# Both ends of a graph attention kernel rearranged, and VectorE's long two-byte sort operations each issued as two of half the length

### What does this kernel compute?

```python
def gnn(embeds, qW, kW, vW, rows, cols):          # rows = src, cols = dst
    q = (embeds[rows] @ qW).reshape(e, HEADS, dh)
    k = (embeds[cols] @ kW).reshape(e, HEADS, dh)
    v = (embeds[cols] @ vW).reshape(e, HEADS, dh)
    exp_s = jnp.exp(jnp.clip(jnp.einsum('ehd,ehd->eh', q, k), -10.0, 10.0))
    norms = segment_sum(exp_s, rows, num_segments=nvar)[rows]
    w = exp_s / (norms + 1e-08)
    return embeds + segment_sum(w[:, :, None] * v, rows, num_segments=nvar).reshape(nvar, d)

x = layernorm(x + gnn(x, qW, kW, vW, src, dst))
```

### What does the change do?

- Start: `src` is loaded in two parts, the first group's columns first; x is loaded four chunks ahead instead of two; some constants are made in `count(0)` instead of before the first `mark`; the first projection goes behind the last `tally` of the first group.
- `unit`: the three operations of 125x1280 two-byte elements (`lhs_1`, `lhs_a`, `lhs_b`) are each issued as two of 125x640. `select`: its products and sums of 7 blocks are each issued as one of 4 and one of 3 blocks.
- Last iterations: the table reads of block numbers are done an iteration earlier, and VectorE's order there is changed.
- End: GpSimd does the division alone; `bn_stats` on VectorE replaces mean, centring, square and its sum; ScalarE applies scale and shift in one operation for each block, after one square root for every two chunks; VectorE writes the last three blocks.

```diff
-        project_after = {"mark0": (0,), "count": (1,), ...}
+        project_after = {f"tally{len(ROUNDS[0]) - 1}": (0,), "count": (1,), ...}
...
-            sp.dma_start(src_i[:, :], src.rearrange("(p c) -> p c", c=EC)).then_inc(s_src, 16)
+            sp.dma_start(src_i[:, 0:GC[0]], src_rows[:, 0:GC[0]]).then_inc(s_src[0], 16)
...
+            sp.dma_start(src_i[:, GC[0]:EC], src_rows[:, GC[0]:EC]).then_inc(s_src[1], 16)
...
             def select(g, i):
...
-                link(nc.vector.tensor_tensor(to..., steps[:, bs, :]..., kb[:, bs, 1:K + 1]..., ALU.mult))
+                for a, b in ((0, 4), (4, n)):
+                    to, bs = pl[:, first + a:first + b, :], slice(n * i + a, n * i + b)
+                    last = nc.vector.tensor_tensor(to..., steps[:, bs, :]..., kb[:, bs, 1:K + 1]..., ALU.mult)
+                link(last)
                 if i:
-                    link(nc.vector.tensor_tensor(pl[:, 0:n, :], pl[:, 0:n, :], pl[:, n:2 * n, :], ALU.add))
+                    for a, b in ((0, 4), (4, n)):
+                        last = nc.vector.tensor_tensor(pl[:, a:b, :], pl[:, a:b, :], pl[:, n + a:n + b, :], ALU.add)
+                    link(last)
...
+            HALVES = (slice(0, P // 2), slice(P // 2, P))
             def unit(g, v, vm, between=lambda i: None):
...
-                nc.vector.tensor_tensor(lhs_1[:, vm, :, :], iota_s[0:EP, :, :], spread(pos_p),
-                                        ALU.is_equal).then_inc(s_one_lhs, 1)
+                for q in HALVES:
+                    last = nc.vector.tensor_tensor(lhs_1[:, vm, q, :], iota_s[0:EP, q, :], spread(pos_p)[:, q, :],
+                                                   ALU.is_equal)
+                last.then_inc(s_one_lhs, 1)
                 between(0)
                 dve.wait_ge(s_one_lhs, v + 1)
-                nc.vector.tensor_tensor(lhs_a[:, vm, :, :], lhs_1[:, vm, :, :], spread(pay_a), ALU.mult)
+                for q in HALVES:
+                    nc.vector.tensor_tensor(lhs_a[:, vm, q, :], lhs_1[:, vm, q, :], spread(pay_a)[:, q, :], ALU.mult)
                 between(1)
-                nc.vector.tensor_tensor(lhs_b[:, vm, :, :], lhs_1[:, vm, :, :], spread(pay_b),
-                                        ALU.mult).then_inc(s_lhs, 1)
+                for q in HALVES:
+                    last = nc.vector.tensor_tensor(lhs_b[:, vm, q, :], lhs_1[:, vm, q, :], spread(pay_b)[:, q, :],
+                                                   ALU.mult)
+                last.then_inc(s_lhs, 1)
...
             def tiles(m, mm, sorts):       # VectorE
...
+                if isinstance(m, int) and m >= NBT - 1:
+                    if there(m - 1):
+                        coming[m - 1] = blocks_of(mybir.EngineType.DVE, m - 1)
+                    if there(m - 2):
+                        blks = coming[m - 2]
+                        dve.wait_ge(s_res, m - 2 + 1)
+                    if m < NBT:
+                        weigh()
+                    for u in range(U):
+                        add_up(u)
+                    if m >= NBT:
+                        weigh()
+                    multiply()
+                    reduce()
+                    clip()
+                    return
...
+                for n in range(i * PC, (i + 1) * PC):                      # VectorE, each chunk of the end
+                    last = nc.vector.bn_stats(stats[:, n, :], acc[:, n, 0:D])
...
+                        last = nc.scalar.activation(yout[i][:, k, :], acc[:, n, 0:D], ACT.Identity,
+                                                    scale=inv[:, n:n + 1], bias=shift[:, n:n + 1])
```

More of the change, by code:

```diff
@@ L95, in rank @@
                     + [f"sel{i}" for i in range(7)] + ["table", "tree", "own"])
-        project_after = {"mark0": (0,), "count": (1,), "base0": (2, 3), "sel0": (4,), "table": (5, 6)}
+        project_after = {f"tally{len(ROUNDS[0]) - 1}": (0,), "count": (1,), "base0": (2, 3), "sel0": (4,), "table": (5, 6)}
         for name in rank(0):
@@ L242, in gnn @@
         den = sb("den", [P, NB, HEADS], f32)
[L243 to L246, removed]
+        stats = sb("stats", [P, NB, 6], f32)
+        both = sb("both", [P, NB], f32)
+        apart = sb("apart", [P, NB], f32)
+        var = sb("var", [P, NB], f32)
+        std = sb("std", [P, NB], f32)
+        inv = sb("inv", [P, NB], f32)
+        shift = sb("shift", [P, NB], f32)
         kv_m = kv[:, :, :, :].rearrange("p r u d -> p (r u d)")
@@ L252, in gnn @@
         stg = kv_m[:, 0:3 * 3 * CH].rearrange("p (i b d) -> p i b d", i=3, d=3 * D)
-        xc = acc_m[:, 0:2 * CH].rearrange("p (i b d) -> p i b d", i=2, d=D)
-        xT = [acc_m[0:D, 2 * CH + i * PC * P:2 * CH + (i + 1) * PC * P].rearrange("p (b n) -> p b n", n=P)
+        xc = acc_m[:, 0:4 * CH].rearrange("p (i b d) -> p i b d", i=4, d=D)
+        xT = [acc_m[0:D, 4 * CH + i * PC * P:4 * CH + (i + 1) * PC * P].rearrange("p (b n) -> p b n", n=P)
               for i in range(2)]
@@ L261, in gnn @@
         xe = end_bufs(steps_m[:, 0:2 * NPC * CH].bitcast(f32), 0)
-        cent = [acc[:, i * PC:(i + 1) * PC, 0:D] for i in range(NPC)]
         yout = end_bufs(kv_m, 0)
-        sq = [kv_m[:, i * CH:(i + 1) * CH].rearrange("p (b d) -> p b d", d=D) for i in (NPC, NPC + 1, NPC + 2)]
+        PAIRS = [(0, 2), (2, 4), (4, 6), (6, NPC)]
         ps_a = pb("ps_a", [P, 512], f32)
@@ L271, in gnn @@
         ps_p = ps_r + ps_t
-        s_x = [sem("s_x0"), sem("s_x1")]
+        s_x = [sem(f"s_x{i}") for i in range(4)]
         s_xe = [sem(f"s_xe{i}") for i in range(NPC)]
         s_two = sem("s_two")
-        s_sum = sem("s_sum")
-        s_mean = sem("s_mean")
-        s_vsum = sem("s_vsum")
         s_xl = sem("s_xl")
         s_w = sem("s_w")
-        s_src = sem("s_src")
+        s_src = [sem("s_src0"), sem("s_src1")]
         s_dst = sem("s_dst")
@@ L336, in gnn @@
         s_y = sem("s_y")
+        s_ylast = sem("s_ylast")
+        s_bn = sem("s_bn")
         s_out = sem("s_out")
@@ L410, in _ @@
             load_x(1, xc[:, 1], s_x[1])
+            sp.dma_start(src_i[:, GC[0]:EC], src_rows[:, GC[0]:EC]).then_inc(s_src[1], 16)
             sp.dma_start(dst_i[:, :], dst.rearrange("(p c) -> p c", c=EC)).then_inc(s_dst, 16)
+            for i in (2, 3):
+                load_x(i, xc[:, i], s_x[i])
             sp.wait_ge(s_xpad, 1)
@@ L417, in _ @@
             for i in range(NPC):
-                if i + 2 < NPC:
+                if i + 4 < NPC:
                     sp.wait_ge(s_xt, 2 * i + 2)
-                    load_x(i + 2, xc[:, i % 2], s_x[i % 2])
+                    load_x(i + 4, xc[:, i % 4], s_x[i % 4])
                 sp.wait_ge(s_prjc, PC * (i + 1))
@@ L433, in _ @@
                 else:
+                    sp.wait_ge(s_ylast, 1)
                     sp.dma_start(out[i * PC * P:(NB - 1) * P, :].rearrange("(b p) d -> p b d", p=P),
@@ L469, in _ @@
                         ).then_inc(s_kv[nm], 16)
-            pool.wait_ge(s_den, 1)
             pool.wait_ge(s_bin, V0[G])
[L473 to L483, removed]
+            for i in range(NPC):
+                pool.wait_ge(s_den, 1 if i == 0 else 2)
+                y = acc[:, i * PC:(i + 1) * PC, 0:D].rearrange("p b (h d) -> p b h d", h=HEADS)
+                nc.gpsimd.tensor_tensor(y, y, den[:, i * PC:(i + 1) * PC, :].unsqueeze(3)
+                                        .to_broadcast([P, PC, HEADS, DH]), ALU.mult).then_inc(s_div, 1)
         @block.tensor
@@ L488, in transpose_x @@
             def transpose_x(i):
-                pe.wait_ge(s_x[i % 2], 16 * (i // 2 + 1))
+                pe.wait_ge(s_x[i % 4], 16 * (i // 4 + 1))
                 if i == 0:
@@ L731, in _ @@
             act.wait_ge(s_wv, NBT)
[L732 to L745, removed]
+            for j, (a, b) in enumerate(PAIRS):
+                act.wait_ge(s_var, j + 1)
+                nc.scalar.activation(std[:, a * PC:b * PC], var[:, a * PC:b * PC], ACT.Sqrt).then_inc(s_std, 1)
+                act.wait_ge(s_inv, j + 1)
+                for i in range(a, b):
+                    for k in range(PC if i < NPC - 1 else 4):
+                        n = i * PC + k
+                        last = nc.scalar.activation(yout[i][:, k, :], acc[:, n, 0:D], ACT.Identity,
+                                                    scale=inv[:, n:n + 1], bias=shift[:, n:n + 1])
                     last.then_inc(s_y, 1)
@@ L770, in _ @@
                                        iota_f[:, 0:P].unsqueeze(2).to_broadcast([P, P, SU])))
[L771 to L779, removed]
             dve.wait_ge(s_const, 1)
@@ L794, in mark @@
                 if i == 0:
-                    if g == 0:
-                        dve.wait_ge(s_src, 16)
+                    if g < 2:
+                        dve.wait_ge(s_src[g], 16)
                     link(nc.vector.tensor_scalar(t, s, 7, None, ALU.logical_shift_right))
@@ L831, in pair, with constants @@
                                                      ALU.add))
+            def constants():
```

(166 more changed lines are left out.)

6 lines of the change are left out of this document (3 added, 3 removed).

### What did one profiled run look like?

One profiled execution on the slowest core, in us unless ns is written; L12 is line 12 of the kernel. 1 busy time (PEld: TensorE's weight loads), 2 busy tenths in 40 slices (PEclk: granted clock), 3 DMA queues, 4 the chain that ended last, 5 costly groups with the idle time before them and its releaser, 6 DMA issues.

```text
span 1574.3 us, 23400 instructions
## 1 busy us (share of the span) xinstructions
PE 1043.3 (66%) x6502; PEld 930.8 (59%) x6503; DVE 1022.2 (65%) x2846; ACT 669.8 (43%) x1464; POOL 944.0 (60%) x911
## 2 busy tenths in 40 slices
PE   6881577766778766788876666877666646566560
PEld 5661476755667656667665655766556645565550
DVE  8973977668867578877746776775544544444456
ACT  4750376612578522477741224775222212222225
POOL 1107277756677656767766676776566656666625
PEclk9995588856689766699876566888655666656565
DMA  4202022222222222222222222222322222222202
GB/s 131 78 0 75 21 64 69 65 56 59 59 66 66 64 61 58 64 64 63 63 68 59 63 69 67 65 63 78 107 68 68 62 60 67 63 68 64 66 26 61
DMA packets 68299, 100.64 MB, mean 64 GB/s; under 512 B 33522, under 2 KB 53874, under 8 KB 68204
## 3 DMA queue, kind: packets, MB, share of 16 engines
q0 software_dynamic: 42240, 86.56, 20.3%
q1 hardware_dynamic: 25964, 12.94, 2.8%
HBM read 92.23 MB, written 7.22 MB: 63 GB/s over the span
## 4 chain that ended last, share of the span: by engine, by line
PE 22%; another core or an unknown queue 22%; DVE 19%; ACT 17%; issue 15%; DVEq 2%; ACTq 1%; DMA 0%; POOL 0%
ACT steps_m L672 10%; PE ps_q L608 8%; PE ps_r L620 6%; ACT oneh L723 3%; DVE acc L1031 3%; ACT onehT L717 3%; PE ps_b L594 2%; PE ps_a L594 2%; PE ps_t L629 2%; DVEq L392 2%; DVE steps_m L800 2%; DVE place_m L940 2%; DVE prod L1039 1%; DVE place_m L944 1%
## 5 line engine op out<-in xcount | busy, mean ns | idle before, releaser
L466 POOL DMA_INDIRECT kv<-kv_table,dst_s x880 | 908.6, 1033 | 543.0 <-issue 492.7
L608 PE MATMUL ps_q<-qt,onehT 128*128 x1760 | 342.2, 364 | 303.3 <-ACT onehT L717 279.3
L608 PEld LDWEIGHTS ps_q<-qt,onehT 128*128 128x128 f32 x1760 | 311.9, 269 | 335.4 <-issue 334.0
L620 PE MATMUL ps_r<-wv,oneh 128*128 128x100 f32 x1760 | 333.5, 358 | 74.3 <-DVE wv L1046 49.0
L620 PEld LDWEIGHTS ps_r<-wv,oneh 128*128 128x128 f32 x1760 | 314.6, 271 | 80.7 <-DVE wv L1046 49.0
L717 ACT ACTIVATE onehT<-ps_t 128x640 f32<-128x640 bf16 x176 | 123.5, 702 | 557.4 <-remote 340.2
L672 ACT ACTIVATE steps_m<-iota_f,pos_t 125x283 f16<-125x283 f32 (+4 forms) x778 | 323.2, 500 | 87.7 <-remote 64.3
L1031 DVE TENSOR_TENSOR acc<-acc,ps_r 128x100 f32 x880 | 222.6, 253 | 138.8 <-remote 57.3
L1039 DVE TENSOR_TENSOR prod<-ps_q,kv 128x480 f32<-128x480 f32 x176 | 115.0, 653 | 174.6 <-remote 137.0
L594 PE MATMUL ps_b<-steps_m,place_m 125*128 125x283 f16 (+4 forms) x778 | 202.1, 295 | 24.3 <-issue 23.4
L594 PE MATMUL ps_a<-steps_m,place_m 125*128 125x283 f16 (+4 forms) x778 | 201.9, 295 | 23.9 <-issue 22.1
(11 more groups left out here) (185 smaller groups left out, 688.8 us busy)
## 6 DMA issues: line engine op xcount, KB each, us to landing
kv<-kv_table,dst_s POOLq DMA_INDIRECT x880
kv_table<-kv SPq DMA_DIRECT2D x7, 672.0 KB, 3.5
acc<-in_x_dram SPq DMA_DIRECT2D x6, 336.0 KB, 4.7
steps_m<-in_x_dram SPq DMA_DIRECT2D x6, 336.0 KB
out_dram<-kv SPq DMA_DIRECT2D x6, 336.0 KB
src_i<-in_src_dram SPq DMA_DIRECT2D x1, 415.0 KB
dst_i<-in_dst_dram SPq DMA_DIRECT2D x1, 415.0 KB
acc<-in_x_dram SPq DMA_DIRECT2D x1, 288.0 KB, 4.0
```

Of the source, the lines that this page charges most:

```text
L466: nc.gpsimd.indirect_dma_start(kv[:, nm, u, :], None, kv_dram, bass.IndirectOffsetOnAxis(ap=dst_s[:, n * U + u:n * U + u + 1], axis=0)).th ...
L608: last = nc.tensor.matmul(ps_q[nm % 2][:, u * D:(u + 1) * D], onehT[:, nm % 2, u * P:(u + 1) * P], qt[:, bass.ds(blks[u], 1), :].rearrange ...
L620: last = nc.tensor.matmul(ps_r[nm % 2][:, u * RW:(u + 1) * RW], oneh[:, nm % 2, u, :], wv[:, nm % 2, u, :], start=True, stop=True)
```

### How fast was the old version?

| What | Value |
|---|---|
| Time, median of 3 runs | 1566.79 us (1565.28 to 1573.89) |
| The profiled execution, its own time | 1576.09 us |
| The profiled execution, its span | 1574.3 us |
| Busy: TensorE matmul, VectorE, ScalarE, GpSimd | 1043.3, 1022.2, 669.8, 944.0 us |
| Chain that ended last: TensorE, an unknown queue, VectorE, ScalarE, issue | 22%, 22%, 19%, 17%, 15% |
| Largest line of that chain | ScalarE's `steps_m`, L672, 10% |
| Mean granted TensorE clock | 0.719 |

### What happened to the run time?

The edit cost 0.73% of the run time.

The kernel with the change takes 1583.18 us, the median of 15 runs (1575.12 to 1590.3), against 1572.20 (1565.28 to 1580.83) for the kernel before in as many runs. The ratio is 1.0073 with a 95% interval of 1.0049 to 1.0098: slower by 11.5 us (7.7 to 15.4), under 1%. The forecast was 1552 us. The profiled execution's own time is 1582.19 us, its span 1579.5.

What follows compares the result with a forecast made beforehand. Four places with different bounds: a serial tail at the end, VectorE pacing the first group, ScalarE and gathers leading the woven stretches. Terms -14.5 -3 -1 +3.2 +4 -3 give about -14 us: 1552 us, range 1536 to 1564.

Steps and rivals of the forecast that it cites:

- 18.5 us: Rearranged ends: predicted savings of 14.5 us in the serial tail, 3 in the last iterations and 1 at the start.
- The end, forecast 14.5 us shorter: Serial tail from VectorE's first operation on den to the span's end: 40.6 us falls to about 23 plus some 3.
- The last iterations, forecast 3 us shorter: Last iterations before the tail: a saving of about 3 us, put down without a derivation.
- The start, forecast 1 us shorter: Start of the kernel: a saving of about 1 us, put down without a derivation.
- The splits, forecast 7.2 us of cost less 3 of gain: Halved VectorE operations: 3.2 us in the first group, 4 in five selects, less 3 for GpSimd's shorter waits.
- 4.0 was forecast for this group (3.2 and 0.8): First group, VectorE setting the pace: 18 units with three extra starts, 3.2 us, plus one select's 13 extra starts.
- where idle time was to take the cost in: Woven stretches: extra starts mostly fall into VectorE's idle time (101 us ahead of L978), as ScalarE's steps and gathers lead.
- the rival of 0.35 us an iteration, 23 us: All 67 woven iterations grow through later TensorE operands and more loop instructions, ending near 1576 us; no separate chance given.
- The credit of 3 us for GpSimd: Gathers: halves shorten descriptors' wait beside two-byte VectorE operations; counted as 3 us, GpSimd being on the chain only in part.

### Why was the prediction wrong?

The measured change is 11.5 us slower (ratio 1.0073, 1.0049 to 1.0098) where 14 us faster was forecast. Main cause: halving the long two-byte operations costs VectorE time that nothing gives back, 6.7 us when done alone (ratio 1.0042, 1.0009 to 1.0075), and the rearranged ends, which were to pay for it with 18.5 us, pay nothing (alone: 1.1 us slower, ratio 1.0007, 0.9986 to 1.0028). Of the 25.5 us between forecast and result 19.6 thus lie in the ends. The two parts sum to 0.49%, and the change was measured at 0.73%; the intervals allow both, and whether something is added when they are together stays open.

- **The end, forecast 14.5 us shorter: 4.1 us shorter. This is the step with the largest error.** The forecast took VectorE's passes over the seven chunks as the pace (right in size: 0.84 and 1.22 us a chunk against 0.84 and 1.2) and added ScalarE only for the last four blocks, at 0.27 us each. In the trace ScalarE has 46 operations in line at 0.366 us (5.12 over 14), in groups of 14 that follow each other nearly without a break, and the first waits until 13.8 us after the first operation on den: for two whole chunks, for three small VectorE operations that take 1.22 to 1.31 us each while GpSimd divides (0.17 or 0.18 once it has ended), and for a table load of 1.28 us. With the new end alone and the shift left out of two of these groups, they took 3.82 us instead of 5.12, and the end became 1.6 us shorter. That kernel took 7.3 us less than the kernel before (3.0 to 11.8), some 1.6 of them by the shift left out: the new end does gain, and the start and the last iterations take it back. The Trainium skill, page "ScalarE: Activation LUTs", section "What ACT_TABLE_LOAD costs", says that each per-partition pointer operand of an activation adds about 93 ns; this case's traces agree, 1.30 us over 14 is 93 ns.
- **The last iterations, forecast 3 us shorter: 3.6 us longer.** The forecast put the saving down without saying from which operations it comes. The order in which VectorE works was changed: the last multiplication went behind the previous iteration's weighing and additions, and exponential, weighing, sum and addition of the last tiles all hang on it. From the multiplication before the last one to the first operation on den it took 14.3 us before and 17.9 after. With the old order put back it took 16.3 us, against 19.8 in a trace of the same chip with the new one; over all traces 13.5 to 16.6 us with the old order.
- **The start, forecast 1 us shorter: longer.** `src` came 3.0 us sooner and VectorE then waited 3.54 us for `dst`, whose load the diff leaves behind two chunks of x and all of `src`. The constants moved behind that wait; `count` began 2.5 us later (23.2 instead of 20.8). With the ends alone changed, the first group's table of gather rows came at 116.8 us, 115.9 before. In the trace of before, 2.6 us of the start went to one VectorE operation that stood beside GpSimd's memset of `acc` (2.90 us instead of 0.31), and in the trace with the ends alone changed none was held up so; by that estimate the new start costs about 3.5 us (116.8 less 113.3).
- **The splits, forecast 7.2 us of cost less 3 of gain: the size of the cost held (6.7 us), the gain did not come.** An extra start costs 0.07 us between neighbouring operations (0.81 us instead of 0.74), near the 0.06 assumed. The forecast put all the cost into the first group and the five selects. Split there alone, the kernel took 4.1 us more (0.8 to 7.5). With all splits and nothing else the first group's table came 1.7 us later; with the memset's 2.6 us taken off the trace of before it is about 4, where 4.0 was forecast for this group (3.2 and 0.8). In the woven stretches alone, where idle time was to take the cost in, it was 3.5 us (-1.6 to 8.6). So that the total of 7.2 came out near is partly luck, unless the woven cost is nothing, and that is not resolved; the rival of 0.35 us an iteration, 23 us, is ruled out. The Trainium skill, page "VectorE: DVE Perf Modes", section "The TRN2 errata — SBUF-src ops pay a fixed extra latency per instruction", says that many small tiles pay this latency once each, a single large one once; the trace agrees in so far as the extra starts cost, 0.07 us each between back-to-back operations of 640 elements.
- **The credit of 3 us for GpSimd** rested on descriptors that take 1033 ns on the mean and 946 on the median. With all splits alone the mean was 1031, after the whole change 1027. Over the eight traces it is 1033 to 1039 with the woven units whole and 1020 to 1031 with them halved: a small gain of GpSimd's own, but no kernel with halved units was faster than the same one without. 6 ns on 880 descriptors are 5 us of an engine that stands on the chain only in part.
- The single executions profiled before and after differ by 5.2 us, less than the medians. Their parts: 3.9 us until the first table (6.5 without the memset's hold-up, which of the two only the trace of before has), 1.7 from the first to the last gather, 3.6 from there to den, and 4.1 back at the end. From the first to the last gather it was 1390.1 us in the trace of before and 1402.0 to 1408.7 in the six traces of the experiments, so the 1.7 us are not a measure of what the splits cost there.

### What carries over to other kernels?

Halving an operation doubles what it pays to start, here 0.07 us more for each half added; what the other engine gains by it has to be seen in that engine's own row, and here its mean moved by 6 ns of 1033. Before counting a rewritten tail by its old leading engine, put every engine's new operations in line with their operands (46 operations at 0.366 us on ScalarE) and ask when the first may start. A load that is started earlier gains nothing when the next one in line (here `dst`) comes no sooner. And before a small delay between two traces is read as the cost of a change, look for an operation that one of them holds up by chance: here a memset of GpSimd's hid 2.6 us.

### What did the runs show of the hardware?

- A second per-row operand (scale and shift both from tiles) makes an activation of 128x96 in a series 0.093 us longer: 5.12 us for 14 against 3.82, the same with Identity and with Copy.
- Three VectorE operations of 128x14 elements took 1.22 to 1.31 us while GpSimd ran its division of 128x672, and 0.17 or 0.18 us when it had ended; one between them took 0.17 us beside it as well.
- Beside GpSimd's memset of 128x4900 (4.18 us) a VectorE TENSOR_SCALAR lasted until 0.11 us after the memset's end, 2.90 us instead of 0.31 and 4.83 instead of 0.25, while two-byte TENSOR_TENSOR operations of 125x1280 beside the same memset kept their 0.81 to 0.83 us and those of 125x640 their 0.88 to 0.89 us for two.
